# One stack transfer per pair, half and side; a later place for the turn of the maxima; their stores issued by ScalarE

## What was changed

One DMA loads all 72 rows of a pair's half and side, where three loaded 24 rows each; for this `parts_dram` is laid out with the three parts of a group together (queries: part outermost, keys: part innermost). In each step TensorE takes the row unit, then the weighted values, then the turn of the maxima or of the output, where all turns stood before the weighted values. The late tile of the last head of a group is weighted a step earlier, with the tiles of the next group's first head from step 3 on. The stores of maxima are issued by ScalarE, at step 4 of the head before, and not by SyncE. The slower general path of the attention, which these inputs don't take, reads the new layout.

```diff
--- before.py
+++ after.py
@@ -102,25 +102,18 @@
 LOWEST = -3.0e38
 
 
-def load_block(sp, dram, stack, pair, half, side, k, loaded):
-
-    at, h = k * NPART * HD, 2 * (pair % 2)
-    group = pair // 2
+def load_side(sp, dram, stack, pair, half, side, loaded):
+
+    h, group = 2 * (pair % 2), pair // 2
+    rows = dram["parts"][side, half, group, :, h:h + 2, :]
     if side == 0:
-        rows = dram["parts"][0, half, :, group, :, h:h + 2, :]
+        rows = rows.unsqueeze(1).to_broadcast([NPART * HD, NPART, 2, S])
     else:
-        rows = dram["parts"][1, half, k, group, :, h:h + 2, :].unsqueeze(0).to_broadcast([NPART, HD, 2, S])
-    sp.dma_start(stack[at:at + NPART * HD, half, side, h:h + 2, :], rows).then_inc(loaded, 16)
-
-
-def load_pair(sp, dram, stack, pair, half, loaded):
-
-    for side in range(2):
-        for k in range(NPART):
-            load_block(sp, dram, stack, pair, half, side, k, loaded)
-
-
-LOADS = 2 * NPART
+        rows = rows.unsqueeze(0).to_broadcast([NPART, NPART * HD, 2, S])
+    sp.dma_start(stack[0:KR, half, side, h:h + 2, :], rows).then_inc(loaded, 16)
+
+
+LOADS = 2
 LEAD = 15
 NEG_LAG = 2
 VERDICT_AT = 5
@@ -226,17 +219,19 @@
 
             return m > 0 and m % GH == 0
 
+        def closes_at(m):
+
+            return 1 if leads_group(m) or m == NH else 2
+
         def weighs_at(step):
 
             m, t = step // SB, step % SB
             if t < 2:
-                return [("tile", m - 1, SB - 2 + t)] if m else []
-            if leads_group(m):
-                tiles = {4: (0, 1), 5: (2, 3), 6: (4,), 7: (5,)}.get(t, ())
+                order = [("tile", m - 1, SB - 2 + t)] if m else []
             else:
-                tiles = (t - 2,)
-            order = [("tile", m, tile) for tile in tiles] if m < NH else []
-            if t == 2 and m:
+                tiles = {3: (0, 1), 4: (2,), 5: (3,), 6: (4,), 7: (5,)}.get(t, ()) if leads_group(m) else (t - 2,)
+                order = [("tile", m, tile) for tile in tiles] if m < NH else []
+            if m and t == closes_at(m):
                 order.append(("late", m - 1, 1))
             if t == SB - 1 and m < NH:
                 order.append(("late", m, 0))
@@ -271,8 +266,16 @@
         def store_parts(sp, b, half, side, k, done):
 
             sp.wait_ge(part[b][k], 2 * half + side + 1)
-            sp.dma_start(dram["parts"][side, half, k, b * (NG // B):(b + 1) * (NG // B), :, :, :].rearrange("g r h t -> (g r h) t"),
-                         parts[b][half][:, side, k, :]).then_inc(done, 16)
+            send_part(sp, b, half, side, k, done)
+
+        def send_part(sp, b, half, side, k, done):
+
+            rows = dram["parts"][side, half, b * (NG // B):(b + 1) * (NG // B), :, :, :]
+            if side == 0:
+                rows = rows[:, k * HD:(k + 1) * HD, :, :].rearrange("g r h t -> g (r h) t")
+            else:
+                rows = rows.rearrange("g (r k) h t -> (g r) k h t", k=NPART)[:, k, :, :]
+            sp.dma_start(rows, parts[b][half][:, side, k, :]).then_inc(done, 16)
 
         @block.sync
         def _(sp):
@@ -286,64 +289,46 @@
             for k in range(1, NPART):
                 store_parts(sp, 0, 0, 0, k, kept[0][k])
             store_parts(sp, 0, 0, 1, 0, kept[1][0])
-            for k in range(NPART):
-                sp.wait_ge(kept[0][k], 16)
-            for k in range(NPART):
-                load_block(sp, dram, stack[0], 0, 0, 0, k, stacks_in[0][0])
             for k in range(1, NPART):
                 store_parts(sp, 0, 0, 1, k, kept[1][k])
-            for k in range(NPART):
-                sp.wait_ge(kept[1][k], 16)
-                load_block(sp, dram, stack[0], 0, 0, 1, k, stacks_in[0][0])
-            load_pair(sp, dram, stack[0], 1, 0, stacks_in[0][1])
+            for side in range(2):
+                for k in range(NPART):
+                    sp.wait_ge(kept[side][k], 16)
+                load_side(sp, dram, stack[0], 0, 0, side, stacks_in[0][0])
+            for side in range(2):
+                load_side(sp, dram, stack[0], 1, 0, side, stacks_in[0][1])
             for side in range(2):
                 for k in range(NPART):
                     store_parts(sp, 0, 1, side, k, stored[0])
             sp.wait_ge(stored[0], FILL * 16)
             for pair in range(2):
-                load_pair(sp, dram, stack[0], pair, 1, stacks_in[1][pair])
-            def store_neg(m):
-
-                tile, h = of_head(m)
-                sp.wait_ge(row_done, slot_at["neg", m] + 1)
-                for half in range(2):
-                    sp.dma_start(tile[KR:KR + NPART, half, 0, h, :].rearrange("k (t c) -> k t c", c=P),
-                                 neg_rows[:, m % 2, :]).then_inc(neg_in[m % 2], 16)
-
-            def fill_block(pair, n, units):
-
-                half, side, k = n // (2 * NPART), n // NPART % 2, n % NPART
+                for side in range(2):
+                    load_side(sp, dram, stack[0], pair, 1, side, stacks_in[1][pair])
+
+            def fill_side(pair, n, units):
+
+                half, side = n // 2, n % 2
                 if units:
                     sp.wait_ge(scored, units)
-                load_block(sp, dram, stack[pair // 2 % 2], pair, half, side, k, stacks_in[half][pair % 4])
-
-            store_neg(0)
+                load_side(sp, dram, stack[pair // 2 % 2], pair, half, side, stacks_in[half][pair % 4])
+
             sp.wait_ge(rows_set, 2)
-            for n in range(2 * FILL):
-                if n == 4:
-                    store_neg(1)
-                fill_block(2, n, 0)
-            for n in range(2 * FILL):
-                fill_block(3, n, 0)
-            store_neg(2)
+            for n in range(4):
+                fill_side(2, n, 0)
+            for n in range(4):
+                fill_side(3, n, 0)
             for k in range(FILL):
                 store_parts(sp, 1, 0, k // NPART, k % NPART, stored[1])
             for pair in range(1, PAIRS):
                 if pair == 2:
                     sp.wait_ge(late_part2, 4)
                     for k in range(FILL):
-                        side, n = k // NPART, k % NPART
-                        sp.dma_start(dram["parts"][side, 1, n, NG // B:NG, :, :, :].rearrange("g r h t -> (g r h) t"),
-                                     parts[1][1][:, side, n, :]).then_inc(stored[1], 16)
+                        send_part(sp, 1, 1, k // NPART, k % NPART, stored[1])
                 if pair == 5:
                     sp.wait_ge(stored[1], 2 * FILL * 16)
-                for n in range(2 * FILL):
-                    if n in (4, 10):
-                        m = 2 * pair + (n + 2) // 6
-                        if m < NH:
-                            store_neg(m)
-                    if pair + 3 < PAIRS:
-                        fill_block(pair + 3, n, 2 * UNITS * pair + 3 * n)
+                if pair + 3 < PAIRS:
+                    for n in range(4):
+                        fill_side(pair + 3, n, 2 * UNITS * pair + 6 * n)
             for n in range(2):
                 sp.wait_ge(neg_in[n], NH // 2 * 32)
             for half in range(2):
@@ -538,20 +523,21 @@
                         score_unit(m, t, part)
                     if t % 4 == 3:
                         score_late(m, t // 4)
-                for kind, n in slots_at(step):
-                    if kind == "row":
-                        row_unit(n)
-                    elif kind == "neg":
+                slots = list(slots_at(step))
+                if slots and slots[0][0] == "row":
+                    row_unit(slots.pop(0)[1])
+                for kind, head, n in weighs_at(step):
+                    if kind == "tile":
+                        weigh(head, n)
+                    else:
+                        weigh_late(head, n)
+                for kind, n in slots:
+                    if kind == "neg":
                         turn_neg(n)
                     elif kind == "out":
                         turn_out(n)
                     else:
                         add_extents()
-                for kind, head, n in weighs_at(step):
-                    if kind == "tile":
-                        weigh(head, n)
-                    else:
-                        weigh_late(head, n)
 
         @block.scalar
         def _(act):
@@ -633,8 +619,19 @@
                 act.wait_ge(late_left, n + 1)
                 act.copy(parts[1][1][:, side, 1, of], left[1][side][:, of]).then_inc(late_part1, 1)
 
+            def store_neg(m):
+
+                tile, h = of_head(m)
+                act.wait_ge(row_done, slot_at["neg", m] + 1)
+                for half in range(2):
+                    act.dma_start(tile[KR:KR + NPART, half, 0, h, :].rearrange("k (t c) -> k t c", c=P),
+                                 neg_rows[:, m % 2, :]).then_inc(neg_in[m % 2], 16)
+
+            store_neg(0)
             for step in range(LAST):
                 m, t = step // SB, step % SB
+                if t == 4 and m + 1 < NH:
```

(9 more changed lines are left out.)

## The program it belongs to

```python
q = x @ Wq
latent_kv = (x @ Wk + x @ Wv) @ W_down_kv
k_rec, v_rec = latent_kv @ W_up_k, latent_kv @ W_up_v
scores = clip(einsum('bhqd,bhkd->bhqk', qh, kh) * scale)
scores = clip(scores * exp(-0.01 * 0.01 * |i - j|))
out = einsum('bhqk,bhkd->bhqd', softmax(scores), vh)
...
# then: projection and LayerNorm, a mixture of 8 experts, linear attention with a gated MLP, a second mixture
```

## The kernel as it stood

| what | value |
|---|---|
| median of 3 runs | 955.69 us (954.72 to 956.01) |
| the profiled execution | 961.13 us, span 959.7 us |
| TensorE busy | 767.0 us, 80% |
| TensorE busy from 250 to 300 us, granted clock | 48.96 of 50 us, 1.00 |
| ScalarE busy from 250 to 300 us | 40.15 us |
| exponentials of 128x512 | 512 of 598 ns |
| loads of stacks | 192 of 96 KB |
| stores of maxima | 64 of 6 KB |
| first and last score matmul | 68.5 and 472.3 us |

### Profiler output for the unedited kernel

One profiled execution on the slowest core, in us unless ns is written; L12 is line 12 of the kernel. 1 busy time (PEld: TensorE's weight loads), 2 busy tenths in 40 slices (PEclk: granted clock), 3 DMA queues, 4 the chain that ended last, 5 costly groups with the idle time before them and its releaser, 6 DMA issues. The chain is left out here.

```text
span 959.7 us, 26447 instructions
## 1 busy us (share of the span) xinstructions
PE 767.0 (80%) x10923; PEld 503.1 (52%) x10923; DVE 603.4 (63%) x1402; ACT 482.2 (50%) x966; POOL 266.0 (28%) x590
## 2 busy tenths in 40 slices
PE   6539699999999999999764857999999595027990
PEld 3216366666666666665343754666665354024770
DVE  3737388888888888887364123676777644772444
ACT  4608378878787878787632334434343322001222
POOL 2528233333333333333304534000000000005531
PEclk9658699999999999999975887999999798557996
DMA  5311231111111111100085124400000002201104
GB/s 185 134 69 68 105 114 57 53 51 55 49 54 52 54 50 54 43 4 4 4 258 153 38 67 156 142 1 2 2 1 1 0 1 70 65 0 38 40 25 142
DMA packets 39559, 59.12 MB, mean 62 GB/s; under 512 B 10340, under 2 KB 21293, under 8 KB 39440
## 3 DMA queue, kind: packets, MB, share of 16 engines
q1 hardware_dynamic: 36320, 51.47, 16.5%
q0 software_dynamic: 2304, 4.74, 1.9%
q10 hardware_dynamic: 816, 1.23, 0.4%
HBM read 42.09 MB, written 15.07 MB: 60 GB/s over the span
## 5 line engine op out<-in xcount | busy, mean ns | idle before, releaser
L860 DVE CUSTOM_DVE_ANT_0 junk<-row,rest 128x1024 bf16<-128x1024 f32 x256 | 312.8, 1224 | 96.3 <-PE row L403 80.7
L644 ACT ACTIVATE prob<-score 128x512 f32<-128x512 f32 x512 | 277.4, 598 | 112.5 <-PE score L403 112.3
L403 PE MATMUL score<-stack 75*32 75x128 bf16 (+3 forms) x3840 | 184.6, 299 | 23.2 <-DMA stack<-neg_rows 12.8
L517 PE MATMUL out_ps<-prob,v_aug 128*32 128x256 f32 x2048 | 162.0, 385 | 1.5 <-POOL prob L771 1.4
L403 PE MATMUL row<-stack 72*32 72x512 bf16 x1928 | 156.1, 386 | 0.2
L403 PEld LDWEIGHTS score<-stack 75*32 75x32 bf16 x3840 | 108.2, 97 | 79.4 <-issue 26.0
L771 POOL TENSOR_SCALAR_AFFINE_SELECT prob<-prob 128x128 f32<-128x128 f32 x256 | 77.7, 304 | 226.9 <-ACT prob L644 222.0
L517 PEld LDWEIGHTS out_ps<-prob,v_aug 128*32 128x32 f32 x2048 | 71.8, 110 | 37.0 <-issue 2.7
L403 PEld LDWEIGHTS row<-stack 72*32 72x32 bf16 x1928 | 59.5, 98 | 17.7 <-issue 2.0
L1490 PE MATMUL up_ps<-rows_t,up_w 128*128 128x320 f32 (+1 forms) x192 | 62.0, 449 | 6.0 <-ACT o_src L1554 3.4
L1776 POOL MEMSET ones<- 128x128 bf16 x2 | 0.4, 204 | 231.7 <-POOLq L1217 212.4
(11 more groups left out here) (305 smaller groups left out, 1055.4 us busy)
## 6 DMA issues: line engine op xcount, KB each, us to landing
stack<-parts_dram SPq DMA_DIRECT2D x192, 96.0 KB
parts_dram<-prob SPq DMA_DIRECT2D x12, 256.0 KB, 3.0
parts_dram<-spare SPq DMA_DIRECT2D x12, 256.0 KB, 3.8
results<-x_tok SPq DMA_DIRECT2D x12, 256.0 KB, 3.7
up_w<-in_L_ffn_w_dram SPq DMA_DIRECT2D x1, 2048.0 KB, 9.7
rows<-x_tok SPq DMA_DIRECT2D x8, 256.0 KB, 3.5
y<-results SPq DMA_DIRECT2D x8, 256.0 KB, 4.0
up_w<-in_L_ffn_wg_dram SPq DMA_DIRECT2D x1, 2048.0 KB, 10.6
```

The costliest lines, as they stand in the source:

```text
L403: last = pe.matmul(out[c:c + 32, :], keys[:, c:c + 32], queries, start=True, stop=True)
L517: last = pe.matmul(out_ps[32 * c:32 * c + 32, h // 2 * (S // 4):(h // 2 + 1) * (S // 4)], v_aug[g % 3][:, t, h, :], moving[:, :, c, :], st ...
L644: act.activation(prob[:, t, w * HALF:(w + 1) * HALF], score[n % NS][:, :], ACT.Exp).then_inc(exped, 1)
L860: dve.tensor_tensor_reduce(junk[:, slot % 2, :], row[slot % 2][:, :], rest[:, S - P - t * P:2 * S - P - t * P], 1.0, LOWEST, ALU.mult, ALU ...
```

## On the chip

The kernel now needs 2.3% less time.

| | before | after |
|---|---|---|
| median | 955.85 us (954.72 to 957.34, 4 runs) | 933.72 us (931.67 to 934.63, 4 runs) |
| ratio, 95% interval | | 0.9765 (0.9743 to 0.9787) |
| span of the profiled execution | 959.7 us | 931.6 us |
| first row unit, first score unit | 36.9, 68.5 us | 39.4, 63.0 us |
| turn of the last head's maxima | 455.7 us | 429.8 us |

The kernel is 2.35% faster, 22 us. The profiled executions differ by 28 us; 23.2 us of that lie in the attention, the other 5 us come from behind the attention, where the code is the same (484.2 and 479.4 us): the profiled execution of before, at 961.1 us, was 5 us above the median of its kernel.

The account below looks back on a forecast made before the run. The prediction took TensorE to set the pace, about 98% busy at full clock from 120 to 455 us. Its sum was 955.7 - 29 - 6 + 15 = 935.7 us, forecast as 936 us, range 920 to 950.

Parts of the forecast that it names:

- 29 us from the start: Before the third head: both DMA waits gone, row units earlier and one half-rate stretch fewer, together 29 us saved.
- 6 us from the turn of the maxima: In each head, the turn placed behind weighted values hides most of TensorE's 7.9 us wait for GpSimd: 6 us saved.
- 15 us for ScalarE's issues: In the heads, ScalarE's issue of the stores of maxima delays TensorE: 15 us lost, taken between 7 and 24 us.
- first score unit earlier (wait, and start of rows): Before the first score unit: the 12.8 us wait goes and the first row units start some 2.5 us earlier.
- second wait gone: At the third head: TensorE's wait, read as a store of maxima queued behind stack loads, goes, saving 9.5 us.
- half-clock time saved: After the second wait: one stretch of about 9 us with TensorE at half rate falls away, worth 4.3 us.
- a transfer of 72 rows should use about three times as many engines: Second half's stack loads: 72-row transfers use about three times the three of sixteen DMA engines, helping remove the 12.8 us wait.
- the first wait was for a store behind loads: Before the first score unit: the 12.8 us wait was read as a store of maxima queued behind stack loads.
- 24 us: ScalarE's issue in 31 heads: if it doesn't overlap the running exponential, TensorE loses 0.8 us a head, 24 us.
- 7 us: ScalarE's issue in 31 heads: if it overlaps the running exponential, TensorE loses 7 us.

## Afterwards

### Why the time came out as predicted, and which terms were wrong

**The main cause.** Two of the three parts make the kernel 22 us faster: the turn of the maxima placed behind weighted values, and the stores of maxima issued by ScalarE and not by SyncE. With the order alone the kernel took 0.9898 of the time before (9.7 us less), with ScalarE's stores alone 0.9880 (11.5 us less). With those two and without wide loads it took 0.9718 and 0.9756 in two comparisons, no more than the whole change (0.9765 and 0.9779). The loads of 72 rows bring nothing on top.

The words used below: TensorE's first wait is the 12.8 us before the first score unit, its second wait the 9.5 us before the third head. Side 0 is the queries, side 1 the keys.

**The time was right, 936 us forecast and 933.7 us measured, because errors cancelled; that is luck.** The sum was 29 us from the start, 6 us from the turn of the maxima, less 15 us for ScalarE's issues. By the profiles the start gave 15.8 us, the heads more, and ScalarE cost nothing:

| term | forecast us | measured us |
|---|---|---|
| first score unit earlier (wait, and start of rows) | 15.3 | 5.5 |
| second wait gone | 9.5 | 9.5 |
| half-clock time saved | 4.3 | 0.8 |
| turn of the maxima | 6 | 9.0 over 26 heads, 1 more before them |
| issue by ScalarE | -15 | 0 |
| end of the attention | 0 | -2.6 |

The measured column adds to 23.2 us, the difference of the two profiles at the end of the attention; the 1 us before the 26 heads is what the other terms leave of it.

**Wrong: "a transfer of 72 rows should use about three times as many engines".** Reading three of sixteen engines out of a DMA share of 0.19 was right, what set the number was not. The loads before had 3 entries in their outermost dimension. So has side 1 of the wide load, a broadcast of three copies of 24 rows, and the new layout left the stores of side 0 with 4, where the old stores had 128 and ran at a share of 1.05 and 407 GB/s. The trace after shows a share of 0.25 and 101 GB/s while these loads and stores run, and then 0.20 and 76 GB/s while the last of the stores drain, as I read it from the three engines that had the loads. The first row unit came 2.4 us later instead of 2.5 us earlier, and the first score unit still waited 4.8 us. With side 1 loaded in three transfers of 24 rows outermost, and the stores given 8, the share was 0.53 with stores and 0.79 with loads, the first score unit came at 53.1 us, where the forecast needed it, and the kernel took 922.3 us. The share overstates that gain: the loads moved 161 GB/s, twice the 78 GB/s of before and not four times.

The Trainium skill has the rule, in DMA: Bandwidth & Descriptors, section "Why a DMA increments its semaphore by 16 and not by 1": a DMA runs on the largest number of engines up to 16 that divides the slowest dimension of both access patterns. Worked out from that rule as an estimate, 3 gives 0.19, 4 gives 0.25, 8 gives 0.50, and 24 gives 12 engines, 0.75; the traces agree, with 0.19 to 0.20, 0.25, 0.53 and 0.79, in a view that reads 1.05 where the rule gives all sixteen.

**Right for the most part: the first wait was for a store behind loads.** With ScalarE's stores alone and the loads as they were, it fell from 12.8 to 3.2 us, and TensorE then waited for the loads; the second wait went from 9.5 us to 1.6 us in two pieces. My inference that both waits were for stores of maxima behind stack loads holds; the 3.2 us that stay belong to the loads. In the whole change part of this is given back, because the loads start 4.3 us later.

The same page of the Trainium skill, section "Rules for kernel authors", says that spreading DMAs over SyncE, ScalarE and GpSimd only saves the sequencer's issue time. No bandwidth was gained here either (the loads ran at 76 to 80 GB/s before and at 77 to 79 GB/s with ScalarE's stores). But the saving was 11.5 us, and more than issue time: a 6 KB store stood behind 12 or 20 loads in SyncE's order, and then again in the queue. The first one was ready at 50.0 us, issued at 58.4 us and moved at 66.8 us; issued by ScalarE at 50.9 us it moved from 53.9 us on, in another queue.

**Too small: the turn.** I priced it by the wait for GpSimd that the profile lists, 0.2 us a head. The timeline shows 0.54 us less from the row unit to the weighted values, of which the turn's own 0.21 us comes back later, which leaves 0.33 us; measured from head to head it is 0.35 us, 12.24 to 11.89 us. Groups of matmuls that follow each other are 0.64 us long and start 0.43 us apart, so they overlap by 0.2 us in the timeline (their ends are modelled, their starts measured). Before a turn that has to wait this overlap is missing, and that comes on top of the listed wait. With TensorE's old order put back the kernel took 10 to 11 us more.

**Wrong: 15 us for ScalarE's issue.** The forecast was a choice between 24 us, if the issue of 1.5 us ran beside no exponential and 0.6 us were free, and 7 us, for which it gave no working. (1.5 less 0.6 is 0.9 and not 0.8 us a head, so the first should have been 28 us.) An issue takes 0.73 us of ScalarE's queue, but the exponentials ahead of it in ScalarE's order run beside it, and each head leaves idle time. TensorE waited for ScalarE not once from 80 to 430 us, and a head took 11.89 us with ScalarE's stores and 11.91 us with SyncE's. The price isn't zero in general. With the old order of TensorE's work it was 0.06 to 0.10 us a head (12.30 and 12.34 us against 12.24 us). With four issues a head the kernel took 38 us more, 1.2 us a head, and TensorE waited 28 times for an exponential. So the edge lies somewhere between two and four issues a head.

**Too large: the clock.** One of two half-rate stretches went, but the other grew. Before, TensorE ran at 0.50 from the first score unit at 68.5 us to 77.6 us and again from 105.9 to 115.1 us; after, from 63.0 to 79.7 us. That is 18.3 against 16.7 us, at half rate 0.8 us lost less. The profiles of the other kernels have 8.5 to 19.4 us for the first stretch. What sets its length isn't settled; no run was made for it. It also moves a single execution of the kernel after: a second profile of it had its first score unit at 65.0 us and a further half-rate stretch at 83 us.

**Missing from the sum: the clock at the end.** From the last turn of maxima to the end of the attention the profiles take 19.8 us before and 22.4 us after. The difference is a stretch of TensorE at half rate, which lies there after, from 434.7 to 441.5 us, and not before: 2.6 us lost in 6.8 us at half rate. Windows of this piece, before and then after, the clock third from the end:

```profile
455.70:475.50 19.80, 17.13 (x380) 9.09 (x380) 5.87 (x18) 15.67 (x31) 9.17 (x18) 1.00 0.02 3
...
429.80:452.30 22.50, 19.22 (x364) 10.03 (x365) 5.87 (x18) 16.00 (x32) 10.02 (x18) 0.85 0.01 3
```

The other profiles fall in the same steps: 19.7 to 19.8 us in the three without such a stretch, 21.1 us in the seven with one of 3.4 us, and 22.3 to 22.4 us in the two with one of 6.8 us. Two executions of the kernel with 24-row loads took 21.1 and 19.8 us, so it isn't a fixed cost of any part of the change. What starts the stretch isn't settled.

### What to carry to other kernels

Read the DMA share as a number of engines (share times 16) and compare it with the outermost dimension of the transfers in flight; in these runs neither rows nor bytes nor the number of transfers set it. Read the GB/s beside it, since more engines can move the same packets more slowly, and look at what stands behind a narrow transfer in its queue: its engines come last for the next transfer too. A small store on the critical path belongs in a queue without bulk loads, and a busy engine can issue it if its idle time covers the issue; measure how much room is left by doubling it. Work that waits for a chain on another engine goes behind work that is ready, and its price is the distance between its neighbours in the timeline, not the wait listed for it.

### What the runs showed of the hardware

- Engines of a transfer follow its outermost dimension: 3 entries gave 0.19 to 0.20 of sixteen engines and 76 to 80 GB/s, 4 beside such loads 0.25 and 101 GB/s, 8 gave 0.53 and 200 GB/s, the old stores' 128 gave 1.05 and 407 GB/s, and loads with 24 gave 0.79.
- More engines aren't always as much more rate: those loads with 24 moved 161 GB/s, with a median of 0.31 us for a packet of 4 KB, where the loads with 3 moved 78 to 80 GB/s at 0.16 us a packet.
- The shares of a later transfer seem to wait behind an earlier one on the engines that have it: from 48 to 52 us the kernel after had only packets of stores in flight, on three engines' worth of share (0.20). That these are the engines of the loads is inferred, from the order in the queue.
- Stores issued by ScalarE run in a queue of their own: the first store of maxima moved 8.4 us after its issue in SyncE's queue, behind loads, and 3.0 us after it in ScalarE's.
- A DMA issue by ScalarE (0.73 us) runs beside the exponentials that stand ahead of it in ScalarE's order, even where they begin later than the issue (by 0.10 and 0.58 us in the timeline of the kernel after), but none behind it starts until it is through: two issues a head cost nothing with the new order and up to 0.10 us a head with the old one, four cost 1.2 us.
- SyncE's issue of a load of 24 rows took a median of 0.70 us with 3 x 8 rows as its outermost dimensions and 0.36 us with 24 rows outermost, and one of 72 rows 0.79 to 0.81 us.
- TensorE, back at work, stayed at half rate for 8.5 to 19.4 us after its first wait, in kernels with the same work, and fell back to it for 0, 3.4 or 6.8 us in the last 20 us of the attention.
